# Pairs of columns in place of pairs of rows in the transform of a 3 x 3 convolution

**Profile.** One profiled execution on the slowest core, in us unless ns is written; L12 is line 12 of the kernel. 1 busy time (PEld: TensorE's weight loads), 2 busy tenths in 40 slices (PEclk: granted clock), 3 DMA queues, 4 the chain that ended last, 5 costly groups with the idle time before them and its releaser, 6 DMA issues.

```text
span 559.9 us, 9357 instructions
## 1 busy us (share of the span) xinstructions
PE 530.8 (95%) x3233; PEld 319.8 (57%) x3233; DVE 540.4 (97%) x507; ACT 508.4 (91%) x485; POOL 159.9 (29%) x105
## 2 busy tenths in 40 slices
PE   1898999999999999999999999999999999999994
PEld 0554565565656556555655655565565556556552
DVE  4998999999999999999999999999999999999995
ACT  4899999999999999999999999999999999999850
POOL 2021333312333321233332133333213333212330
PEclk9999999999999999999999999999999999999998
DMA  8539899999999999999999999999999999997765
GB/s 284 217 116 236 251 293 290 289 262 270 323 274 323 302 275 284 289 292 295 312 300 262 288 300 291 294 302 301 286 296 274 293 311 309 278 275 184 174 174 235
DMA packets 27960, 152.63 MB, mean 273 GB/s; under 512 B 3488, under 2 KB 3488, under 8 KB 27936
## 3 DMA queue, kind: packets, MB, share of 16 engines
q1 hardware_dynamic: 18576, 102.77, 48.5%
q0 software_dynamic: 8784, 48.98, 45.0%
q10 hardware_dynamic: 576, 0.59, 0.3%
HBM read 100.94 MB, written 51.38 MB: 272 GB/s over the span
## 4 chain that ended last, share of the span: by engine, by line
PE 46%; DVE 30%; issue 19%; ACT 2%; DMA 1%; DVEq 1%; ACTq 0%
PE odd_rows L786 23%; PE even_rows L786 22%; DVE parts L617 15%; DVE y L632 9%; DVE plane L583 1%; DMA x<-in_x_dram 1%; DVE newton L606 1%; DVE norm_scale L612 1%; ACT junk L440 1%; DVEq L158 0%; DVE neg_var L595 0%; DVE rstd L601 0%; PE odd_rows L777 0%; ACT junk L408 0%; PE odd_rows L772 0%
## 5 line engine op out<-in xcount | busy, mean ns | idle before, releaser
L786 PE MATMUL odd_rows<-parts,w_lhsT 128*128 128x385 f16 (+1 forms) x1536 | 266.1, 330 | 3.4 <-DVE parts L617 3.1
L786 PE MATMUL even_rows<-parts,w_lhsT 128*128 128x385 f16 (+1 forms) x1536 | 265.6, 330 | 2.9 <-DVE parts L617 1.9
L617 DVE SCALAR_TENSOR_TENSOR parts<-plane,norm_scale,parts 128x1568 f16<-128x1568 f32 x127 | 233.8, 1844 | 1.8 <-ACT parts L394 1.8
L331 POOL TENSOR_TENSOR plane<-x 128x1512 f32<-128x1512 f32 x31 | 105.8, 3413 | 374.3 <-DVE parts L617 374.3
L786 PEld LDWEIGHTS even_rows<-parts,w_lhsT 128*128 128x128 f16 x1536 | 150.1, 98 | 108.3 <-DVE parts L617 2.6
L394 ACT ACTIVATE parts<-plane,norm_scale 128x1568 f16<-128x1568 f32 x127 | 199.8, 1596 | 9.7 <-ACT plane L434 5.2
L786 PEld LDWEIGHTS odd_rows<-parts,w_lhsT 128*128 128x128 f16 x1536 | 147.9, 99 | 102.7 <-DVE parts L617 4.4
L440 ACT ACTIVATE junk<-x,negmean 128x3136 f16<-128x3136 f32 x32 | 92.9, 2904 | 0.1
L400 ACT ACTIVATE junk<-x 128x3136 f16<-128x3136 f32 x31 | 87.0, 2806 | 0.0
L632 DVE SCALAR_TENSOR_TENSOR y<-even_rows,out_scale,d_sb 128x784 f32<-128x784 f32 x62 | 63.7, 1027 | 0.0
L632 DVE SCALAR_TENSOR_TENSOR y<-odd_rows,out_scale,c_sb 128x784 f32<-128x784 f32 x62 | 63.6, 1026 | 0.0
(11 more groups left out here) (66 smaller groups left out, 111.3 us busy)
## 6 DMA issues: line engine op xcount, KB each, us to landing
x<-in_x_dram SPq DMA_DIRECT2D x64, 784.0 KB, 11.1
out_dram<-y SPq DMA_DIRECT2D x63, 784.0 KB, 5.5
y<-in_x_dram POOLq DMA_DIRECT2D x61, 784.0 KB, 12.1
out_dram<-y SPq DMA_DIRECT2D x2, 392.0 KB, 4.7
y<-in_L_conv_weight_dram ACTq DMA_DIRECT2D x1, 576.0 KB, 6.6
wp_sb<-in_L_conv_Wp_dram ACTq DMA_DIRECT2D x1, 0.5 KB, 7.6
wn_sb<-in_L_conv_Wn_dram ACTq DMA_DIRECT2D x1, 0.5 KB, 8.0
bias_sb<-in_L_conv_bias_dram ACTq DMA_DIRECT2D x1, 0.5 KB, 7.7
```

What stands on the lines that cost most here:

```text
L331: nc.gpsimd.tensor_tensor(plane[B][:, 0:PAIRS - 1, :], even[:, 0:PAIRS - 1, :], even[:, 1:, :], ALU.subtract).then_inc(plane_ready[B], 1)
L617: nc.vector.scalar_tensor_tensor(part(img, j, LO), plane[j][:], norm_scale[:, b_slice(img)], part(img, j, HI), ALU.mult, ALU.subtract).the ...
L786: ins = nc.tensor.matmul(product_ps(odd, b, b + 1)[:, 0, :, to:to + n], w_lhsT[:, prod, kw, :], part(img, prod, which)[:, b * BANK_ROWS:(b ...
```

**Starting point.**

- time, median of 3 runs: 561.8 us (561.44 to 563.65)
- profiled execution, span: 559.9 us
- TensorE (PE) busy: 530.8 us, 95%, 3233 instructions
- VectorE (DVE) busy: 540.4 us, 97%, 507 instructions
- ScalarE (ACT) busy: 508.4 us, 91%, 485 instructions
- GpSimd (POOL) busy: 159.9 us, 29%, 105 instructions
- chain that ended last: PE 46%, DVE 30%, issue 19%, ACT 2%

**Reference program.**

```
tern = where(w_norm > delta, 1, where(w_norm < -delta, -1, 0))
wq   = where(tern > 0, Wp*tern, where(tern < 0, Wn*tern, tern))
v    = (x - mean_g) / sqrt(var_g + 1e-5)        # over 4 channels x 56 x 56
out  = x + conv2d(v, wq, padding=1) + bias      # x: (32, 128, 56, 56) float32
```

**Patch.** The transform goes along the width: planes are made from pairs of columns, 56 rows of 28 column pairs, and the three plain taps go along the height. A tap above or below is then a run of whole rows, shifted by one row, in place of 7 pieces of 55 elements. A bank holds 14 rows of 28. Each read of the input for a plane, and each write of the output, takes every other element of a row; the edge of A and of B is a column. All sizes are the same.

```diff
-    PAIRS = H // 2
-    ROWS = PAIRS // HALVES
-    COLS = ROWS * W
-    BANK_ROWS = PAIRS // BANKS
-    BANK_COLS = BANK_ROWS * W
+    PAIRS = W // 2
+    ROWS = H // HALVES
+    COLS = ROWS * PAIRS
+    BANK_ROWS = H // BANKS
+    BANK_COLS = BANK_ROWS * PAIRS
...
-        plane = [sb(f"plane{j}", [P, PAIRS, W]) for j in range(4)]
-        parts = sb("parts", [P, 2, 4, 2, PAIRS, W], F16)
+        plane = [sb(f"plane{j}", [P, H, PAIRS]) for j in range(4)]
+        parts = sb("parts", [P, 2, 4, 2, H, PAIRS], F16)
...
+        def columns(t, odd):
+            return t[:].rearrange("p h (w o) -> p h w o", o=2)[:, :, :, odd]
+
+        def columns_of(t, b0, b1, odd):
+
+            return t[:].rearrange("p (b r) (w o) -> p b r w o", b=BANKS, o=2)[:, b0:b1, :, :, odd]
...
-                    even = x_sb[img.buf][:, 0:H:2, :]
-                    nc.gpsimd.tensor_tensor(plane[B][:, 0:PAIRS - 1, :], even[:, 0:PAIRS - 1, :], even[:, 1:, :],
+                    even = columns(x_sb[img.buf], EVEN)
+                    nc.gpsimd.tensor_tensor(plane[B][:, :, 0:PAIRS - 1], even[:, :, 0:PAIRS - 1], even[:, :, 1:],
                                             ALU.subtract).then_inc(plane_ready[B], 1)
...
-                    nc.scalar.activation(plane[A][:, 0, :], xs[:, 1, :], ACT.Identity, bias=bias)
-                    nc.scalar.activation(plane[B][:, PAIRS - 1, :], xs[:, H - 2, :], ACT.Identity,
+                    nc.scalar.activation(plane[A][:, :, 0], xs[:, :, 1], ACT.Identity, bias=bias)
+                    nc.scalar.activation(plane[B][:, :, PAIRS - 1], xs[:, :, W - 2], ACT.Identity,
                                          bias=bias).then_inc(edges_ready, 1)
...
-                    nc.vector.scalar_tensor_tensor(plane[C][:], xs[:, 0:H:2, :], neg2mean[:, b_slice(img)],
-                                                   xs[:, 1:H:2, :], ALU.add, ALU.add).then_inc(plane_ready[C], 1)
+                    nc.vector.scalar_tensor_tensor(plane[C][:], columns(xs, EVEN), neg2mean[:, b_slice(img)],
+                                                   columns(xs, ODD), ALU.add, ALU.add).then_inc(plane_ready[C], 1)
...
-                    nc.vector.tensor_tensor(plane[D][:], xs[:, 1:H:2, :], xs[:, 0:H:2, :],
+                    nc.vector.tensor_tensor(plane[D][:], columns(xs, ODD), columns(xs, EVEN),
                                             ALU.subtract).then_inc(plane_ready[D], 1)
...
-                    odd = x_sb[img.buf][:, 1:H:2, :]
-                    nc.vector.tensor_tensor(plane[A][:, 1:, :], odd[:, 1:, :], odd[:, 0:PAIRS - 1, :],
+                    odd = columns(x_sb[img.buf], ODD)
+                    nc.vector.tensor_tensor(plane[A][:, :, 1:], odd[:, :, 1:], odd[:, :, 0:PAIRS - 1],
                                             ALU.subtract).then_inc(plane_ready[A], 1)
...
-                    nc.vector.scalar_tensor_tensor(rows_of(y_sb[img.buf], h, odd), product_ps(odd, 2 * h, 2 * h + 2),
+                    nc.vector.scalar_tensor_tensor(columns_of(y_sb[img.buf], 2 * h, 2 * h + 2, odd), product_ps(odd, 2 * h, 2 * h + 2),
                                                    out_scale[:, p, 0:1], other[:, 2 * h:2 * h + 2],
                                                    ALU.mult, ALU.add).then_inc(done, 1)
...
-                    for kw, which in ((1, HI), (0, HI), (0, LO), (2, HI), (2, LO), (1, LO)):
-                        to, of = max(1 - kw, 0), max(kw - 1, 0)
-                        n = W - abs(kw - 1)
-                        ins = nc.tensor.matmul(product_ps(odd, b, b + 1)[:, 0, :, to:to + n], w_lhsT[:, prod, kw, :],
-                                               part(img, prod, which)[:, b * BANK_ROWS:(b + 1) * BANK_ROWS, of:of + n],
-                                               start=(kw, which) == (1, HI) and prod in (C, D), stop=(kw, which) == (1, LO),
+                    for kh, which in ((1, HI), (0, HI), (0, LO), (2, HI), (2, LO), (1, LO)):
+
+                        r0 = max(b * BANK_ROWS, 1 - kh)
+                        r1 = min((b + 1) * BANK_ROWS, H + 1 - kh)
+                        ins = nc.tensor.matmul(product_ps(odd, b, b + 1)[:, 0, r0 - b * BANK_ROWS:r1 - b * BANK_ROWS, :],
+                                               w_lhsT[:, prod, kh, :], part(img, prod, which)[:, r0 + kh - 1:r1 + kh - 1, :],
+                                               start=(kh, which) == (1, HI) and prod in (C, D), stop=(kh, which) == (1, LO),
```

More of the change, by code:

```diff
@@ L33, in conv_preact_kernel @@
     TAPS = 3
-    PAIRS = H // 2
-    ROWS = PAIRS // HALVES
-    COLS = ROWS * W
-    BANK_ROWS = PAIRS // BANKS
-    BANK_COLS = BANK_ROWS * W
+    PAIRS = W // 2
[3 more added lines that the diff above has]
+    BANK_COLS = BANK_ROWS * PAIRS
+    FIRST_ROWS = ROWS + 1
     GROUP_N = CH // GROUPS * H * W
-    assert CH == P and weight.shape == (P, P, TAPS, TAPS) and PAIRS % HALVES == 0
+    assert CH == P and weight.shape == (P, P, TAPS, TAPS) and H % HALVES == 0 and W % 2 == 0
     assert N_IMG % X_BUFS == 0 and N_IMG >= 2 * X_BUFS
-    assert PAIRS % BANKS == 0 and BANK_COLS <= VAR_COL and TAPS * P <= PSUM_BANK
+    assert H % BANKS == 0 and BANKS % HALVES == 0 and BANK_COLS <= VAR_COL and TAPS * P <= PSUM_BANK
     x_dram = x.rearrange("n c h w -> n c (h w)")
@@ L55, in conv_preact_kernel @@
         x_sb = [sb(f"x{b}", [P, H, W]) for b in range(X_BUFS)]
-        plane = [sb(f"plane{j}", [P, PAIRS, W]) for j in range(4)]
-        parts = sb("parts", [P, 2, 4, 2, PAIRS, W], F16)
-        c_sb = sb("c_sb", [P, BANKS, BANK_ROWS, W])
-        d_sb = sb("d_sb", [P, BANKS, BANK_ROWS, W])
+        plane = [sb(f"plane{j}", [P, H, PAIRS]) for j in range(4)]
+        parts = sb("parts", [P, 2, 4, 2, H, PAIRS], F16)
+        c_sb = sb("c_sb", [P, BANKS, BANK_ROWS, PAIRS])
+        d_sb = sb("d_sb", [P, BANKS, BANK_ROWS, PAIRS])
         y_sb = [sb(f"y{b}", [P, H, W]) for b in range(X_BUFS)]
@@ L102, in product_ps @@
             banks = (odd_ps if odd else even_ps)[:].rearrange("p (b c) -> p b c", c=PSUM_BANK)
-            return banks[:, b0:b1, 0:BANK_COLS].rearrange("p b (r w) -> p b r w", w=W)
+            return banks[:, b0:b1, 0:BANK_COLS].rearrange("p b (r w) -> p b r w", w=PAIRS)
         x_loaded = [sem(f"x_loaded{b}") for b in range(X_BUFS)]
@@ L205, in part, with first_rows @@
             return parts[:, img.pair, j, which]
[L207 to L212, removed]
+        def first_rows(t, h):
+            return t[:, h * FIRST_ROWS:FIRST_ROWS + h * (H - FIRST_ROWS), :]
+        def columns(t, odd):
+            return t[:].rearrange("p h (w o) -> p h w o", o=2)[:, :, :, odd]
+        def columns_of(t, b0, b1, odd):
+            return t[:].rearrange("p (b r) (w o) -> p b r w o", b=BANKS, o=2)[:, b0:b1, :, :, odd]
         block = ctx.enter_context(nc.Block())
@@ L220, in half_of @@
                 def half_of(t, h):
-                    return t[:, 2 * ROWS * h:2 * ROWS * (h + 1), :].rearrange("p h w -> p (h w)")
+                    return t[:, ROWS * h:ROWS * (h + 1), :].rearrange("p h w -> p (h w)")
                 def in_dram(t, img, h):
@@ L341, in add_residual @@
                     pool.wait_ge(odd_done, written)
-                    y = y_sb[img.buf][:, 2 * ROWS * h:2 * ROWS * (h + 1), :].rearrange("p h w -> p (h w)")
+                    y = y_sb[img.buf][:, ROWS * h:ROWS * (h + 1), :].rearrange("p h w -> p (h w)")
                     of = (out_dram if p else x_dram)[img.count(plus=-p * N_IMG)][:, h * 2 * COLS:(h + 1) * 2 * COLS]
@@ L405, in sum_first_x @@
                     wait(act, sumsq_ready, img.count())
-                    halves = [x_sb[img.buf][:, 2 * ROWS * h:2 * ROWS * (h + 1), :].rearrange("p h w -> p (h w)")
+                    halves = [x_sb[img.buf][:, ROWS * h:ROWS * (h + 1), :].rearrange("p h w -> p (h w)")
                               for h in range(HALVES)]
@@ L418, in make_first_hi @@
                     for h, ready in ((0, half_hi_ready), (1, hi_ready[C])):
-                        nc.scalar.activation(half_rows(part(img, C, HI), h), half_rows(plane[C], h), ACT.Copy,
+                        nc.scalar.activation(first_rows(part(img, C, HI), h), first_rows(plane[C], h), ACT.Copy,
                                              scale=norm_scale[:, b_slice(img)]).then_inc(ready, 1)
@@ L587, in make_first_b @@
                     plane_free(img, B)
-                    even = x_sb[img.buf][:, 0:H:2, :]
-                    nc.vector.tensor_tensor(plane[B][:, 0:PAIRS - 1, :], even[:, 0:PAIRS - 1, :], even[:, 1:, :],
+                    even = columns(x_sb[img.buf], EVEN)
+                    nc.vector.tensor_tensor(plane[B][:, :, 0:PAIRS - 1], even[:, :, 0:PAIRS - 1], even[:, :, 1:],
                                             ALU.subtract).then_inc(plane_ready[B], 1)
@@ L622, in make_first_lo @@
                         dve.wait_ge(hi, p + 1 if h == 0 else img.count(plus=1))
-                        nc.vector.scalar_tensor_tensor(half_rows(part(img, C, LO), h), half_rows(plane[C], h),
```

(17 more changed lines are left out.)

**After the run.** The kernel needs nearly the same time, 0.49% less.

The changed kernel took 559.37 us (median of 4 runs, 558.97 to 559.53) against 562.04 us (561.44 to 563.65) for the kernel before, measured together: a ratio of 0.9951, 95% interval 0.9939 to 0.9963, so 2.7 us or half a per cent less. The profiled execution's span is 557.8 us, against 559.9 us before.

The account below looks back on a forecast made before the run. VectorE was taken to pace one image and TensorE the next, so a faster TensorE saves at most 3 us of 561.8. Part of that or nothing gave 560.3 us, not a sum of terms; range 556 to 576.

Parts of the forecast that it names:

- Two engines pace the loop in turn: Steady image loop: VectorE paces one image, TensorE the next; faster TensorE gives at most 0.19 us every second image, 3 us.
- 16.3 us of work an image: TensorE's chain through one image: four planes of 4.0 us and two statistics steps of 0.13 us.
- The matmuls stay, only the breaks can pay: TensorE's planes: matmuls and 9,296 columns a plane unchanged; only the cost of broken rows can go, at most 0.12 us a plane.
- Part of the 3 us or nothing: Whole kernel: the likeliest outcome, some or none of the 3 us saved, 560.3 us.
- the half per cent that was given the chance of 0.5: Whole kernel: time within half a per cent of the kernel before, chance 0.5; faster 0.2, slower 0.3.
- Steps of two cost VectorE nothing: VectorE's reads for planes and output writes: taking every other float was expected to add no time.
- The rival that put a tenth on these instructions: VectorE's C, D, A and four outputs a tenth slower: 0.94 us an image, 30 us, 592 us; slower had chance 0.3.
- GpSimd's B: GpSimd's work for plane B, 3.4 us: may grow by some tenths before anything waits.
- ScalarE's edge columns: ScalarE's two edge columns: 0.34 us each, with some idle time behind them.

**Why the prediction was right.**

The main cause: the taps that run over whole rows let the 24 matmuls of a plane take 3.94 us on TensorE in place of 3.99, about 0.2 us an image, and with that VectorE no longer waits 0.19 us in every second image for the small matmul from which it takes the variance; 28 images of the steady loop took 458.0 us in place of 460.75. The unbroken taps alone, put into the kernel before, gave 559.15 us, and the changed kernel with its taps broken again into 7 pieces of 55 took 561.77 us, against 562.04 before and 559.37 after.

**Two engines pace the loop in turn, and the gain is bounded by VectorE.** The prediction put the bound at 0.19 us in every second image, 3 us in all. This held: periods from variance to variance were 16.55 and 16.36 us in turn and are 16.36 us throughout, and the gap of 0.19 us is gone from 14 of 28 images. With four of the 96 matmuls an image left out of the changed kernel, the time stayed at 559.04 us and all periods at 16.36 us, and VectorE was busy in all of 400 us: it alone sets the pace.

The prediction gave TensorE 16.3 us of work an image, four planes of 4.0 and two statistics steps, which is less than VectorE's 16.36; why the two took turns even so can be read off the timeline of TensorE before:

```profile
260.96 4.16 PE L786 MATMUL odd_rows<-parts,w_lhsT 128*128 128x392 f16 x24 [0.18 <-DVE parts L617]
264.95 4.15 PE L786 MATMUL even_rows<-parts,w_lhsT 128*128 128x392 f16 x24
...
277.05 0.28 PE L777 MATMUL odd_rows<-sums,group_mean 128*128 128x1 f32 x2
277.31 4.16 PE L786 MATMUL odd_rows<-parts,w_lhsT 128*128 128x392 f16 x24
```

Plane D, the first row, has to wait for its low part (the second of its two float16 parts, made by VectorE) and starts 0.15 us after VectorE's variance (260.81 to 260.96). From there TensorE needs 16.09 us to the start of the next variance's matmul, and 0.31 us more pass until VectorE takes its result (277.05 to 277.36). Together 16.55, against the 16.36 us that VectorE needs by itself: VectorE comes 0.19 us late. It is these two hand-overs that the 16.3 us left out. (The prediction has that matmul begin at 277.21, which is where the chain, counting a row only from the end of the one before it, takes it up.) In the next image the low part is ready in time, the last row shows no wait, and VectorE's own 16.36 us decide. So a saving on TensorE shows in every second image only: half of it reaches the mean. The other way it holds too: where only the writing of the taps was left in pieces, the plane took 4.02 us, 0.03 us more (0.1 us an image), and the long periods grew by 0.1 us and the short ones not at all.

**The matmuls stay, only the breaks can pay.** Right, and the prediction bounded the size but did not work it out: at most 0.12 us a plane, from 3.99 us measured against 3.87 us for 9,296 columns at 2.4 GHz. Measured were 0.05 us, 0.2 us an image. The prediction said that this more than covers the gap; it covers it narrowly. After the change the variance's matmul starts at 275.89 us; taking the 0.31 us from its start to VectorE's variance as before (277.05 to 277.36), its result is there at 276.20, and VectorE takes it at 276.23: 0.03 us to spare. With the taps unbroken in the kernel before, at 3.95 us a plane, 0.03 us of the gap are left.

**Part of the 3 us or nothing was called likeliest, 560.3 us.** That is the middle between the whole 3 us, to which the working led (VectorE alone sets the pace), and none of it, and not a sum; the range from 556 to 576 us is wide beside it. Of the 3 us 2.7 came, so the time is 559.37 us, about 1 us below the forecast and at the very edge of the half per cent that was given the chance of 0.5. The rows of the kernel before would have given the size. In TensorE's groups by form, from 60 to 500 us (busy us, mean ns of one), the broken 385 columns take as long as the unbroken 392:

```profile
L786 PE MATMUL even_rows<-parts,w_lhsT 128*128 128x385 f16 x860 | 178.1, 330 | 0.0
...
L786 PE MATMUL even_rows<-parts,w_lhsT 128*128 128x392 f16 x431 | 115.6, 330 | 0.0
```

Seven columns fewer at 2.4 GHz should save 2.9 ns (in the changed kernel 364 columns took 316 ns and 392 took 328, as much a column); sixteen such matmuls a plane then lose 0.05 us to the breaks, 0.19 us an image by this estimate, just the gap. With the breaks taken out of the kernel before, 385 columns took 327 ns.

**Steps of two cost VectorE nothing.** C took 1826 ns against 1834, an output write 1.02 us against 1.03; from one instruction's start to the next nothing changed. In the changed kernel with its taps broken C took 1837 ns, in the kernel before with its taps unbroken 1835, so the 8 ns are not the steps' doing. The Trainium skill, "Advanced Engine Details and Errata", section "Memory Cachelines", has 16-byte lines in SBUF and asks for at least two hits on each; a step of two floats makes just two, and the trace agrees (1826 ns against 1834). The rival that put a tenth on these instructions (9.4 us an image there, 9.45 by the page's rows), 592 us, did not come about: the changed kernel with its taps broken took 561.77 us, so the steps cost the kernel nothing either.

**GpSimd's B was given room to grow by some tenths.** It fell, from 3.41 to 2.77 us, without any effect: in the changed kernel with the taps broken it was as short, and the time was the old one. **ScalarE's edge columns** went from 332 to 397 ns each; no wait for them grew.

**What to carry to other kernels.**

Where two engines wait for each other by turns, look at the period of the loop image by image and not at the mean: a gap in every second period tells that a saving on one engine is paid at half, and the size of the gap tells how much can be saved before the other engine sets the pace alone. Bound the gain by that other engine's own chain before asking how large the saving is; beyond it everything turns into waits, here with four of 96 matmuls an image left out and the time still 559.04 us. What a broken access costs may stand in the profile already: compare matmuls of different forms by their columns, as 385 broken columns that took the 330 ns of 392 unbroken ones. A layout that gives TensorE whole runs was worth half a per cent here, because the other engines took its steps without a wait, which has to be seen in their rows.

**What the runs showed of the hardware.**

- A matmul of 385 columns in 7 pieces of 55 took 3 ns more than an unbroken one (mean row 330 ns against 327), as long as one of 392 unbroken columns (330): 0.05 us a plane over 16 such matmuls (3.99 us against 3.94 or 3.95). Whether each piece costs the time of a column was not tried with pieces of another length. One broken side is enough: 4.00 us with only the reading broken, 4.02 us with only the writing broken, 3.99 to 4.00 with both. The same section of the Trainium skill, "Advanced Engine Details and Errata", "Memory Cachelines", says of PSUM that any access that isn't contiguous "significantly slows down matmuls"; for pieces of 55 floats the runs show under two per cent of a matmul (3 ns of 165), and as much for pieces in reading. Why both sides together cost no more than one stays open.
- GpSimd's subtraction of 1512 floats took 2771 ns where it reads every other float in 56 runs of 27, and 3413 ns where it reads 27 whole rows of 56. Whether the step or the length of the runs does it was not tried.
- ScalarE's edge of 56 elements took 397 ns as a column, one element from each row, against 332 as a row.
